# z projected and stored in the scan stage; the gate by Silu and the sigmoid of r by tanh

### What is the reference?

```python
def attn(x):                                  # d_inner 512, d_state 16
    residual = x                              # x is already layer-normed once
    xz = layernorm(x, in_norm_alpha, in_norm_bias) @ in_proj_w.T + in_proj_b
    x_in, z = split(xz, 2)
    x_conv = silu(conv4(x_in) + conv_b)
    Bm, Cm = split(x_conv @ x_proj_w.T + x_proj_b, 2)
    delta = clip(softplus(x_conv @ dt_proj_w.T + dt_proj_b), 1e-4, 10)
    # per step t: h = exp(clip(delta*A, -10, 0)) * h + delta*B*x_conv
    # every 16 steps: h is scaled so that its norm over the 16 states is at most 10
    # y = sum_n C*h + D*x_conv
    y = selective_scan(x_conv, delta, A, Bm, Cm, D_param)
    y = y * silu(z)
    out = y @ out_proj_w.T + out_proj_b
    return layernorm(residual + out, norm_alpha, norm_bias)

def ffn(x):                                   # x_prev is x one step earlier
    r = sigmoid((mu_r*x + (1-mu_r)*x_prev) @ W_r.T)
    k = (mu_k*x + (1-mu_k)*x_prev) @ W_k.T
    return r * (square(relu(k)) @ W_v.T)

x = x + attn(layernorm(x))
x = x + ffn(layernorm(x))
```

### What does the change do?

z is projected in the scan stage instead of in the second, right behind the dbx matmuls of pair 6, moved to SBUF with its bias and stored (512 KB per tile); xnT is no longer stored. To make room the stack of dbx operands has two slots instead of four. In the scan stage the B projection, the gather of y, the split of u, the first convolution tap and the sigmoid stand at other places of the order. The second stage reads z, applies Silu in one instruction, and makes sigmoid(r) as (1 + tanh(r/2))/2, with the half put into the square of k.

```diff
-    PART = (0, 3, 10, 16, 22, 27, 29, 32, 42, 48, 54, 60, 64)
+    PART = (0, 3, 10, 16, 22, 27, 30, 32, 42, 48, 54, 60, 64)
-        stack = sb("stack", [P, GR, B * E + B * N], F32R)
+        stack = sb("stack", [P, 2, B * E + B * N], F32R)
+        z = sb("z", [P, EG, B * T])
+        p_ab, p_ca, p_cb = [p_a, p_b], [p_c, p_a], [p_c, p_b]
...
 # SyncE, fill_stack
                 if k == 0:
                     sp.wait_ge(s_ul, (B + 1) * (tile + 1))
-                need(sp, s_dbx, SLOTS * (tile - 1) + 4 * k + 4)
+                else:
+                    need(sp, s_dbx, SLOTS * tile + 4 * (k - 2) + 4)
...
 # SyncE, body
-                if inside(i, 0):
-                    fill_stack(i, 3)
...
+                if inside(i, 1):
+                    sp.wait_ge(s_z, EG * (i + 2))
+                    sp.dma_start(z_d[bass.ds((i + 1) * P, P), :], z[:, :, :].rearrange("p e n -> p (e n)")).then_inc(s_z_st, 16)
                 if inside(i, 0):
                     load_c(i, 1)
+                    fill_stack(i, 2)
...
-                    sp.wait_ge(s_xnt, 2 * (i + 3))
-                    sp.dma_start(xnt_d[bass.ds((i + 2) * P, P), :], work[:, 0:DT2 * B * T]).then_inc(s_xnt_st, 16)
...
                     load_c(i, 2)
+                    fill_stack(i, 3)
...
 # ScalarE, scan stage
+                def move_z(half):
+                    act.wait_ge(s_z_ps, 2 * f1 + half + 1)
+                    if half == 0:
+                        need(act, s_z_st, 16 * f1)
+                    for e in (2 * half, 2 * half + 1):
+                        sc.activation(z[:, e, :], p_cb[half][:, (e % 2) * 256:(e % 2) * 256 + 256], ACT.Identity, bias=z_b[:, e:e + 1]).then_inc(s_z, 1)
...
                     if k == 0:
                         act.wait_ge(s_conv, 13 * (f1 + 1))
-                        act.wait_ge(s_xnt_st, 16 * (f1 + 1))
+                        act.wait_ge(s_z_ps, 2 * (f1 + 1))
...
+                    if c == 5 and now:
+                        split_u(0)
+                        split_u(1)
                     new_decays(B * c)
...
+                    if c == 5 and soon:
+                        conv_tap()
...
+                    if c == 4 and now:
                         move_bc()
...
-                    if c == 5:
-                        if now:
-                            split_u(0)
-                            split_u(1)
-                        if soon:
-                            conv_tap()
                     if c == 6:
                         if inside(i, 3):
                             deviations(i + 3)
+                        new_decays(B * c + 1)
                         if soon:
                             sigmoid(0)
                             sigmoid(1)
                             sigmoid(2)
-                    new_decays(B * c + 1)
+                    else:
+                        new_decays(B * c + 1)
+                    if c == 7 and soon:
+                        move_z(0)
+                        move_z(1)
                     if c == 7 and inside(i, 3):
                         norm1(i + 3)
...
 # TensorE, scan stage
                 def dt_proj(e):
                     if e == 0:
                         pe.wait_ge(s_xconv, f2 + 1)
                         pe.wait_ge(s_xin, EG * (f2 + 1))
+                        pe.wait_ge(s_z, EG * (f2 + 1))
...
+                def z_proj(half):
+                    if half == 0:
+                        pe.wait_ge(s_xnt, DT2 * (f1 + 1))
+                        if inside(i, 1):
+                            pe.wait_ge(s_uh, B * (f2 + 1))
+                            pe.wait_ge(s_ul, (B + 1) * (f2 + 1))
+                    else:
+                        pe.wait_ge(s_xin, EG * (f1 + 1))
+                    for e in (2 * half, 2 * half + 1):
+                        for k in range(DT2):
+                            ins = te.matmul(p_cb[half][:, (e % 2) * 256:(e % 2) * 256 + 256], w_z[:, k, e * P:(e + 1) * P],
+                                            xnT[:, k, :], start=(k == 0), stop=(k == DT2 - 1))
+                    ins.then_inc(s_z_ps, 1)
...
                         if now:
-                            bc_proj()
+                            c_proj()
                     if c == 4:
+                        if now:
+                            b_proj()
                         if soon:
                             in_proj(0)
                             in_proj(1)
-                        if old:
-                            gather_y(2, 0, 8)
                     if c == 5:
                         if now:
                             turn_u()
                         if old:
-                            gather_y(2, 8, N)
+                            gather_y(2, 0, N)
                     if c == 6 and old:
                         gather_y(3, 0, N)
                     if c < NCH - 1 and inside(i, 0):
                         make_dbx(i, par, B * c + 2)
+                    if c == 6 and soon:
+                        z_proj(0)
+                        z_proj(1)
...
 # second stage
-                sc.activation(sig_r[u % 2][:, :, :].rearrange("p b d -> p (b d)"), p_r[:, :], ACT.Sigmoid).then_inc(s_sr, 1)
+                sc.activation(th_r[u % 2][:, :, :].rearrange("p b d -> p (b d)"), p_r[:, :], ACT.Tanh, scale=0.5).then_inc(s_sr, 1)
...
-            def sigmoid_z(u):
-                need(act, s_gate, EG * (u - 1))
-                for e in range(EG):
-                    act.wait_ge(s_z_ps, 2 * u + e // 2 + 1)
-                    sc.activation(sig[u % 2][:, e, :], p_z[:, e * W:(e + 1) * W], ACT.Sigmoid, bias=z_b[:, e:e + 1]).then_inc(s_sig, 1)
+            def silu_z(u):
+                act.wait_ge(s_ld_y[u % 3], 48 * (u // 3 + 1))
+                sc.activation(z[u % 3], z[u % 3], ACT.Silu).then_inc(s_gate, 1)
...
-                sc.activation(k, k, ACT.Square).then_inc(s_kact, 1)
+                sc.activation(k, k, ACT.Square, scale=math.sqrt(0.5)).then_inc(s_kact, 1)
 # ScalarE, order per tile
...
                     norm2(j)
+                    move_xf(j)
                 if has(j + 1):
                     norm1(j + 1)
-                if has(j):
-                    move_xf(j)
+                if has(j + 3):
+                    silu_z(j + 3)
                 if has(j - 1):
-                    sigmoid_r(j - 1)
+                    tanh_r(j - 1)
                 if has(j + 3):
-                    sigmoid_z(j + 3)
+                    weigh_xc(j + 3)
                 if has(j):
                     square_k(j)
-                if has(j + 3):
-                    weigh_xc(j + 3)
 # TensorE, order per tile
...
                     turn_xf(j)
-                if has(j + 3):
-                    z_proj(j + 3)
-                if has(j):
-                    k_proj(j)
                 if has(j + 2):
                     out_proj(j + 2)
                 if has(j):
+                    k_proj(j)
+                if has(j):
                     r_proj(j)
                     v_proj(j)
 # VectorE: make_gate is gone, the gate is applied from z
...
-                v.tensor_tensor(ygT[u % 2][:, :, :], y[u % 3], gate[:, :, :], ALU.mult).then_inc(s_ygT, 1)
+                v.tensor_tensor(ygT[u % 2][:, :, :], y[u % 3], z[u % 3], ALU.mult).then_inc(s_ygT, 1)
```

More of the change, by code:

```diff
@@ L30, in need, with mamba_scan_phase @@
         eng.wait_ge(sem, value)
-def mamba_scan_phase(nc, x, xn1_d, xnt_d, y_d, xc_d, c_d, w, arenas, ident, buf):
+def mamba_scan_phase(nc, x, xn1_d, z_d, y_d, xc_d, c_d, w, arenas, ident, buf):
     B, L, D = x.shape
@@ L75, in mamba_scan_phase @@
         w_in = sb("w_in", [P, DT2, E])
+        w_z = sb("w_z", [P, DT2, E])
         w_dt = sb("w_dt", [P, EG, E])
@@ L79, in mamba_scan_phase @@
         in_b = sb("in_b", [P, EG])
+        z_b = sb("z_b", [P, EG])
         dt_b = sb("dt_b", [P, EG])
@@ L139, in mamba_scan_phase @@
         s_xn1, s_rec, s_xn2 = (sem(n) for n in ("s_xn1", "s_rec", "s_xn2"))
-        s_xn1_st, s_xnt_st = sem("s_xn1_st"), sem("s_xnt_st")
+        s_xn1_st = sem("s_xn1_st")
+        s_z_ps, s_z, s_z_st = sem("s_z_ps"), sem("s_z"), sem("s_z_st")
         s_xnt_ps, s_xnt, s_xin_ps, s_xin, s_halo = (sem(n) for n in ("s_xnt_ps", "s_xnt", "s_xin_ps", "s_xin", "s_halo"))
@@ L178, in _ @@
                 (in_b[:, :], w["in_bx"]),
+                (w_z[:, :, :], w["in_wT"][:, E:2 * E].rearrange("(k p) e -> p k e", p=P)),
+                (z_b[:, :], w["in_bz"]),
                 (dt_b[:, :], w["dt_b"]),
@@ L216, in fill_stack @@
                     for dst, src in (
[L217 to L220, removed]
+                        (stack[hh, k % 2, :], stage_hi[rows, :]),
+                        (stack[hl, k % 2, 0:B * E], stage_hi[rows, 0:B * E]),
+                        (stack[hl, k % 2, B * E:], b_lo[rows, :]),
+                        (stack[lh, k % 2, :], stage_lo[rows, :]),
                     ):
@@ L256, in body @@
                 if inside(i, 1):
+                    load_c(i + 1, 0)
```

(95 more changed lines are left out.)

19 lines of the change are left out of this document (7 added, 12 removed).

### Where does the old version spend its time?

How to read it: one execution, slowest core, us unless ns; L and a number is a source line. 1 busy time by engine, 2 the same in 40 slices (tenths; PEclk the granted TensorE clock), 3 DMA queues, 4 the chain that set the end, 5 groups by cost and what they waited for, 6 DMA issues and landing times. The chain is left out here.

```text
span 1564.7 us, 19822 instructions
## 1 busy us (share of the span) xinstructions
PE 1177.4 (75%) x5440; PEld 965.0 (62%) x5440; DVE 1292.3 (83%) x1932; ACT 997.7 (64%) x2452; POOL 738.6 (47%) x427
## 2 busy tenths in 40 slices
PE   2453869695959595959595959595968696799986
PEld 1342757484847484748484848484847586677775
DVE  2479898989888888888889888888899865888885
ACT  3767676767666766676767666757666413777774
POOL 0036556564736374747474746474746661111110
PEclk8765888797978797979697979697979798999998
DMA  2242232314141314141314141414040453344410
GB/s 75 56 90 57 75 74 70 82 62 90 55 97 48 91 52 96 48 96 48 96 48 102 41 105 39 109 34 115 22 109 18 106 183 109 130 156 154 150 53 27
DMA packets 80245, 127.71 MB, mean 82 GB/s; under 512 B 22160, under 2 KB 44304, under 8 KB 80144
## 3 DMA queue, kind: packets, MB, share of 16 engines
q1 hardware_dynamic: 80144, 126.67, 30.0%
HBM read 71.04 MB, written 29.62 MB: 64 GB/s over the span
## 5 line engine op out<-in xcount | busy, mean ns | idle before, releaser
L316 POOL TENSOR_TENSOR sb_decay<-sb_decay,sb_c_ring 128x1024 f32<-128x1024 f32 x254 | 593.3, 2357 | 516.7 <-DVE sb_inj L889 516.7
L903 DVE TENSOR_TENSOR_SCAN sb_decay<-sb_decay,dbx 128x1024 f32<-128x1024 f32 x256 | 571.5, 2274 | 12.5 <-DVE dbx L892 1.0
L644 PE MATMUL p_y<-sb_decay,sb_ident 128*128 128x256 f32 x1920 | 450.5, 392 | 10.9 <-ACT sb_yo L453 10.9
L471 ACT ACTIVATE sb_decay<-sb_dt,sb_a_neg 128x256 f32<-128x256 f32 x1024 | 426.8, 496 | 0.0
L644 PEld LDWEIGHTS p_y<-sb_decay,sb_ident 128*128 128x128 f32 x1920 | 371.6, 196 | 69.8 <-ACT sb_yo L453 13.7
L580 PE MATMUL dbx<-sb_bd,sb_stack 48*128 48x256 f32 x1024 | 192.3, 323 | 223.8 <-DVE sb_decay L903 213.3
L580 PEld LDWEIGHTS dbx<-sb_bd,sb_stack 48*128 48x128 f32 x1024 | 149.9, 208 | 272.0 <-DVE sb_decay L903 237.9
L487 ACT ACTIVATE sb_sq<-sb_decay 128x64 f32<-128x64 f32 x256 | 78.6, 307 | 290.1 <-DVE sb_decay L903 288.4
L815 DVE TENSOR_SCALAR sb_decay<-sb_decay 128x768 f32<-128x768 f32 (+2 forms) x192 | 169.4, 882 | 27.7 <-ACT sb_decay L471 20.7
L593 PE MATMUL p_a<-sb_xconv,sb_w_dt 128*128 128x256 f32 x256 | 93.2, 527 | 74.4 <-DVE sb_xconv L782 74.4
L593 PEld LDWEIGHTS p_a<-sb_xconv,sb_w_dt 128*128 128x128 f32 x256 | 64.5, 264 | 92.9 <-DVE sb_xconv L782 40.8
(11 more groups left out here) (128 smaller groups left out, 1608.0 us busy)
## 6 DMA issues: line engine op xcount, KB each, us to landing
sb_c_ring<-c_d SPq DMA_DIRECT2D x128, 256.0 KB, 4.2
sb_stack<-sb_stage_hi SPq DMA_DIRECT2D x128, 66.0 KB, 2.4
sb_stack<-sb_stage_lo SPq DMA_DIRECT2D x128, 66.0 KB, 2.4
xc_d<-sb_xconv SPq DMA_DIRECT2D x16, 512.0 KB, 2.6
sb_stack<-sb_stage_hi SPq DMA_DIRECT2D x128, 64.0 KB, 2.3
y_d<-sb_yo SPq DMA_DIRECT2D x16, 512.0 KB, 3.2
sb_decay<-xc_d SPq DMA_DIRECT2D x16, 512.0 KB, 3.7
sb_decay<-y_d SPq DMA_DIRECT2D x16, 512.0 KB, 4.7
```

The lines of the kernel that those rows point to most:

```text
L316: pl.tensor_tensor(h, h, cc, ALU.mult).then_inc(s_p, 1)
L471: ins = sc.activation(decay[1 - par][:, :, :, m * CH:(m + 1) * CH], dt[:, e, :].rearrange("p (b c t) -> p b c t", b=B, t=CH), ACT.Exp, sca ...
L644: ins = te.matmul(p_y[:, 0:B * T], ident[:, :], decay[1 - par][:, :, :, m * CH:(m + 1) * CH], start=(n == 0), stop=(n == N - 1))
L903: v.tensor_tensor_scan(hh, hh, dbx[:, b, :], 0.0, ALU.mult, ALU.add).then_inc(s_scan, 1)
```

### How long did it take before?

| what | value |
|---|---|
| time, median of 3 | 1566.93 us |
| the profiled execution: time, span | 1566.61 us, 1564.7 us |
| busy, whole span: TensorE, VectorE, ScalarE, GpSimd | 75%, 83%, 64%, 47% |
| scan stage, 200 to 1200 us: VectorE busy, granted TensorE clock | 88%, 0.85 |
| second stage, 1360 to 1480 us: TensorE, VectorE, ScalarE busy | 92%, 86%, 75% |
| the same stretch: granted TensorE clock, data moved | 1.00, 136 to 158 GB/s |
| z matmuls of the second stage (L1193), 256 | 60.7 us busy, 392 ns each |
| a table load of ScalarE in the second stage, two per tile | 1283 ns |
| xn stored per tile (xnt_d) | 256 KB |

### What happened to the run time?

Change in run time: -4.0%.

The changed kernel takes 1504.69 us (median of 4 runs, 1504.2 to 1505.05) against 1566.95 us; the ratio is 0.9601, 95% interval 0.9585 to 0.9618, that is 62 us less. In the profiled executions the spans are 1564.7 us and 1503.2 us.

A forecast was written before the change was run, and what follows sets the result against it. It took both stages to be bound by chains between engines more than one engine's sum, with ScalarE binding the second stage after the change. 1567 - 38 (second stage) - 32 (scan) + 2 (weights) = 1499 us; predicted 1498, range 1468 to 1532.

The forecast's parts named there:

- Three waits of VectorE in a scan tile would go, worth 3.5 us: Scan stage, tile of 76 us: waits of 1.19 us for dbx, 0.90 for the split of u, 1.46 for pair 7's squares go.
- The z matmuls fit in TensorE's gap: Scan stage: the z matmuls, 3.8 us in the second stage before, fit in the TensorE gap behind pair 6.
- The z moves cost 1.2 us a tile, through the wait ahead of the dt projection: Scan stage: four ScalarE moves of z, where the next dt projection waits, charged 1.2 us; net gain 2.3 us over 14 tiles.
- 2 us for the weights: Start of the kernel: the additional weights cost about 2 us.
- The second stage would fall to 11.8 us a tile, with ScalarE's sum as the bound, and give 38 us: Second stage: from 14.17 us a tile, ScalarE binding; about 31 us over 13 steady tiles, some 7 us at the start.
- TensorE's clock: Second stage, in the slower case: TensorE, less busy, is granted its lower clock, which helps eat that stage's gain.
- case for a slower kernel: dbx matmuls held up 4 us per scan tile beyond gains, separate tables, lower TensorE clock: about 1600 us; slower 0.05.
- The order of ScalarE's moves counts in the second stage: Second stage: moving xfT ahead of norm1 removes VectorE's 1.64 us idle per tile.
- Silu and tanh might need a table each: Second stage, in the slower case: Silu and Tanh need a table each, which helps eat that stage's gain.

### Why the prediction came out right, and where its steps were off

The kernel became 62 us faster (1566.95 to 1504.69 us), and the forecast was 1498 us. The main cause is the new order of work in the scan stage, which takes away waits of VectorE: put alone on the kernel before, it took 42 us off (ratio 0.9738). Putting z into the scan stage and Silu, tanh and a new order into the second took off the other 20 us: the second stage fell from 254.9 to 228.6 us, and against the kernel with the new scan order alone the scan stage lost 11.9 us by the traces. How the second stage's gain divides between the z matmuls, the gate and ScalarE's passes is open, as no run took one of them out alone.

- **Three waits of VectorE in a scan tile would go, worth 3.5 us.** Right in kind, and near in size. VectorE's waits for the squares, for dbx (B times u, which TensorE makes) and for the split of u were 26.6, 21.4 and 11.7 us over 950 us (12.4 tiles), 4.8 us a tile. Of these, 0.7 us a tile are short waits for squares at other pairs, which no order took away, so 4.1 us could go. The 3.5 us were read from one tile, in which VectorE waited 1.19 us for dbx, where the mean of a tile is 1.7 us. With the order alone 9.1 and 3.8 us are left, and a tile is 3.2 us shorter (76.72 to 73.52 us).
- **The z matmuls fit in TensorE's gap.** Right: in the tile read they end at 667.3 us, and the dbx matmuls behind them are done 2.6 us before they are needed. The granted clock is higher with them (0.90 instead of 0.86), but that isn't where the gain comes from: the kernel with the new scan order and without them had the lower clock and the shorter tiles. Whether the higher clock pays for part of z's price wasn't tested.
- **The z moves cost 1.2 us a tile, through the wait ahead of the dt projection.** The place was right, the price too high: that projection starts 0.25 us behind the last move, and VectorE then waits up to 2 us for dt. Between the changed kernel and the one with the new scan order alone the net price is 0.41 us a tile, since the one without z has other waits at other places. At the two ends of the stage the difference is 6.1 us more, where the forecast had 2 us for the weights; no run shows what the weights alone cost. The trace of the kernel without z is of a run 3.3 us under its median, so z's price may be that much smaller in all. In all the scan stage came out 35.2 us shorter where 30 us was forecast.
- **The second stage would fall to 11.8 us a tile, with ScalarE's sum as the bound, and give 38 us.** This is the step that failed. It gave 26.3 us: 20.1 us over 13 tiles (14.15 to 12.61 us each, where 31 us was forecast), 4.1 us at the start where 7 us was, 2.2 us at the end. No one engine's sum is the bound: ScalarE is busy 80% of the stretch (130.75 of 163.9 us, 10.1 us a tile) and VectorE 83%. A ring through both is: VectorE needs 8.3 us from the product with v to norm1's factors, and then ScalarE's norm1, table load, Silu and tanh take 3.9 us before the product with v can start again, which makes 12.3 us. The forecast had added ScalarE's work and its wait for the transposes, and left out that ScalarE waits for VectorE too (0.87 us for the statistics and 0.49 us for norm1's factors in the tile read) and which of its work VectorE then waits for. With tanh put ahead of Silu, and Silu's table loaded first, tiles fell to 11.74 us and the kernel to 1499.47 us, so Silu was on that ring.
- **TensorE's clock.** The forecast had it only in its case for a slower kernel. With 3.8 us of matmuls gone from a tile, TensorE was busy 83% of the time where it had been 91%, and its granted clock was 0.93 where it had been 1.00, with the out projection at 5.41 us instead of 3.72 us in some tiles. That costs 0.6 us in each of the five tiles of 12.95 us, and from the start of the stage to its first move of xfT the clock is 0.62 where it was 0.84.
- **The order of ScalarE's moves counts in the second stage.** Right, but it needs the other part. With xfT moved ahead of norm1 in the kernel before and nothing else changed, a tile fell by only 0.48 us (1560.18 us in all), with TensorE busy 93% of it; with norm1 put back ahead of xfT in the changed kernel the time rose from 1504.69 to 1514.9 us.
- **Silu and tanh might need a table each.** They don't, in the order of the change. The Trainium skill, page "ScalarE: Activation LUTs", section "Table sets: the hidden batching unit", says that tables are loaded as sets of functions and that using functions of one set in a row saves loads. The traces agree: two loads a tile with Silu then tanh, three with tanh then Silu (1510.65 us), three with Silu then sigmoid (1518.93 us).

The total came within 7 us partly by luck, because two errors offset each other: the scan stage gave 5 us more and the second stage 12 us less than forecast.

### What carries over to other kernels?

Sum a wait over the whole stage before pricing it, and take off what the change doesn't touch: one tile showed 1.19 us of wait for dbx where the mean was 1.7 us, while a third of the waits for squares stayed. When work leaves an engine, ask what waits in a ring through two engines, not which engine has the largest sum, and move off the ring what the other engine doesn't wait for. Count the table loads after every change of ScalarE's order: the same two functions cost one load or two by which comes first, and an activation of one column ahead can choose the table.

### What was not expected of the hardware?

- Silu then tanh shared one table load of 1283 ns, tanh then Silu took two: behind the table loaded for tanh another load was placed ahead of Silu, while Silu's served tanh. A Silu of one column (0.20 us) ahead of tanh brought it back to one.
- A table load cost its 1.28 us and no more: the Silu behind it starts at 1356.96 us, 1.29 us after the load began, and the load itself 1.11 us after the start of the norm1 moves that take 1.09 us. The Trainium skill, page "ScalarE: Activation LUTs", section "What ACT_TABLE_LOAD costs", states about 1283 ns for the load and about 1380 ns of drain with it; the first agrees, the second isn't seen in these rows, and the rows decide here. With a third load in each tile (the sigmoid in place of tanh) a tile grew by 1.16 us.
- With TensorE busy 83% of a stretch in one kernel and 91% in the other, the granted clock was 0.93 and 1.00, and a group of 16 matmul records that took 3.72 us at 1.00 took 5.41 us in the tiles where it was 0.68. What made it fall in one tile and not in the next wasn't tested.
